# Reordered VectorE work and fewer semaphore waits in a gather and read-back stage

**Profiler page.** How to read it: one execution, slowest core, us unless ns; L and a number is a source line. 1 busy time by engine, 2 the same in 40 slices (tenths; PEclk the granted TensorE clock), 3 DMA queues, 4 the chain that set the end, 5 groups by cost and what they waited for, 6 DMA issues and landing times.

```text
span 3497.5 us, 47684 instructions
## 1 busy us (share of the span) xinstructions
PE 2555.0 (73%) x10701; PEld 1852.5 (53%) x10701; DVE 2307.0 (66%) x4510; ACT 1065.1 (30%) x3137; POOL 2584.1 (74%) x2706
## 2 busy tenths in 40 slices
PE   5676776676666766669999999995766665666677
PEld 4454543444444444458888888443444444444565
DVE  8977877776776777756767777785445455554455
ACT  3343333333333333335555555561000000000022
POOL 6777777777777777777777776676777777777775
PEclk8988888888899889889999999997988888887898
DMA  6554344444444444468888898453333333333343
GB/s 165 156 151 119 106 155 150 155 152 159 153 155 152 157 155 150 142 226 277 287 289 286 286 291 283 138 176 124 103 101 101 101 101 101 101 101 101 107 133 118
DMA packets 275040, 565.29 MB, mean 162 GB/s; under 512 B 55583, under 2 KB 121110, under 8 KB 274771
## 3 DMA queue, kind: packets, MB, share of 16 engines
q0 software_dynamic: 119808, 329.02, 30.6%
q1 hardware_dynamic: 146304, 223.88, 20.0%
q10 hardware_dynamic: 8660, 9.41, 0.8%
HBM read 419.19 MB, written 142.88 MB: 161 GB/s over the span
## 4 chain that ended last, share of the span: by engine, by line
POOL 44%; PE 24%; issue 20%; DMA 6%; DVE 4%; ACT 1%; DVEq 1%; SPq 0%; POOLq 0%; ACTq 0%
POOL arena L619 24%; POOL messages L547 12%; PE ps L1140 11%; POOL arena L541 8%; PE ps L952 7%; DMA messages<-arena 4%; PE ps L1072 3%; PE ps L1173 2%; DMA arena<-messages 1%; ACT arena L729 1%; PE ps L1101 1%; DVE ps L2002 1%; DVE ps L2001 1%; DVE arena L1758 0%; PE ps L1061 0%
## 5 line engine op out<-in xcount | busy, mean ns | idle before, releaser
L619 POOL DMA_INDIRECT arena<-x_table,wh x832 | 828.2, 995 | 263.8 <-issue 253.1
L547 POOL DMA_INDIRECT messages<-arena x832 | 823.1, 989 | 263.2 <-issue 229.2
L541 POOL DMA_INDIRECT arena<-in_x,arena x832 | 789.6, 949 | 295.2 <-issue 235.7
L1211 PE MATMUL ps<-arena 128*128 x2048 | 621.3, 461 | 387.9 <-SPq L495 387.5
L1211 PEld LDWEIGHTS ps<-arena 128*128 128x128 f32 x2048 | 452.7, 229 | 561.3 <-issue 488.7
L952 PE MATMUL ps<-arena 128*128 128x128 f32 x3328 | 451.0, 293 | 150.0 <-ACT arena L665 89.7
L952 PEld LDWEIGHTS ps<-arena 128*128 128x128 f32 x3328 | 426.5, 205 | 224.6 <-ACT arena L665 135.7
L729 ACT ACTIVATE arena<-ps,arena 128x256 f32<-128x256 f32 x832 | 326.5, 475 | 686.9 <-PE ps L1072 577.0
L1072 PE MATMUL ps<-arena 128*128 128x256 f32 x1664 | 475.2, 437 | 6.3 <-issue 3.6
L2174 DVE TENSOR_TENSOR node_a<-node_a,ps 128x256 f32 x256 | 107.5, 420 | 521.6 <-PE ps L1211 520.0
L665 ACT ACTIVATE arena<-arena 128x256 f32<-128x256 f32 x832 | 352.5, 494 | 226.4 <-DMA arena<-in_x,arena 226.1
(11 more groups left out here) (280 smaller groups left out, 3328.4 us busy)
## 6 DMA issues: line engine op xcount, KB each, us to landing
arena<-messages SPq DMA_DIRECT2D x464, 260.0 KB
arena<-in_x SPq DMA_DIRECT2D x304, 128.0 KB, 2.8
gate_rows<-arena SPq DMA_DIRECT2D x49, 384.0 KB, 2.9
arena<-gate_rows SPq DMA_DIRECT2D x49, 384.0 KB, 3.0
arena<-in_x,arena POOLq DMA_INDIRECT x832
messages<-arena POOLq DMA_INDIRECT x832, 2.6
arena<-x_table,wh POOLq DMA_INDIRECT x832, 2.8
arena<-in_x SPq DMA_DIRECT2D x48, 256.0 KB, 2.9
```

Source lines behind the costliest of these rows:

```text
L541: nc.gpsimd.indirect_dma_start(out=big[:, s, j, 0:D], out_offset=None, in_=x, in_offset=bass.IndirectOffsetOnAxis(ap=ids[:, j:j + 1], axis ...
L547: nc.gpsimd.indirect_dma_start(out=messages, out_offset=bass.IndirectOffsetOnAxis(ap=ids[:, j:j + 1], axis=0), in_=big[:, s, j, :], in_off ...
L619: nc.gpsimd.indirect_dma_start(out=last_rows[:, (g + 1) % LAST_ROWS, j * D:(j + 1) * D], out_offset=None, in_=x1_table, in_offset=bass.Ind ...
L1211: last = nc.tensor.matmul(ps[g % LAST_SUMS][:, 0:D], last_hot[h][:, j, :], last_rows[:, bass.ds(k, 1), j * D:(j + 1) * D].rearrange("p o d ...
```

**Timings so far.**

- time, median of 3: 3509.01 us
- profiled execution: its time, its span: 3499.24 us, 3497.5 us
- busy in the whole span: PE 73%, DVE 66%, ACT 30%, POOL 74%
- busy from 2000 to 2100 us: PE 97.75, DVE 71.29, ACT 55.40, POOL 73.83 us (79 gathers)
- granted TensorE clock, DMA share, same stretch: 1.00, 0.91, 292 GB/s
- one gather on POOL, of four per group: 0.95 us, and 0.30 us of issue before the next

**Computes.**

```python
def ref(feat, src, dst, iw, ow, ...):
    h = normalise_columns(feat)
    feat_in, feat_out = h @ W_in + b_in, h @ W_out + b_out
    a_in  = segment_sum(feat_in[src]  * iw[:, None], dst, num_segments=N)
    a_out = segment_sum(feat_out[dst] * ow[:, None], src, num_segments=N)
    ...   # gates, layer norm, a second layer with one more segment_sum over the edges
```

**Change tried.** Six waits go or are moved, the two copies of `keep` swap places, `hot_in` waits for an addition of VectorE instead of a matmul of TensorE, and `both(g)` has a new order. In `both`, `before`, `now` and `after` are the pairs of groups g-1, g and g+1; `add_half` adds one unit of a pair, and waits for VectorE's last addition only where `own` is true.

```diff
@@ keep (ScalarE)
+                    nc.scalar.activation(back_units..., pair[:, k, 2 * u:2 * u + 2, D + 1:D + 3], ACT.Copy)
                     need(act, S["back_kept"], 2 * q + u)
-                    nc.scalar.activation(back_ids..., pair[:, k, 2 * u:2 * u + 2, D + 3], ACT.Copy)
-                    nc.scalar.activation(back_units..., ACT.Copy).then_inc(S["back_kept"], 1)
+                    nc.scalar.activation(back_ids..., pair[:, k, 2 * u:2 * u + 2, D + 3], ACT.Copy).then_inc(S["back_kept"], 1)
@@ in_mm (TensorE)
                 pe.wait_ge(S["in_hot"], g + 1)
-                need(pe, S["in_added"], g - 1)
@@ hot_in (VectorE)
-            def hot_in(g, s, numbers):
-                need(dve, S["in_mm"], g - 1)
+            def hot_in(g, s, numbers, added=None):
+                if added:
+                    dve.wait_ge(S["back_added"], added)
+                else:
+                    need(dve, S["in_added"], g - 1)
@@ add_in (VectorE)
                 dve.wait_ge(S["in_mm"], g + 1)
-                need(dve, S["in_added"], g)
@@ in_end
+                dve.wait_ge(S["in_added"], hi * RING - 1)
@@ hot_back
                 dve.wait_ge(S["back_rel"], q + 1)
-                need(dve, S["back_mm"], 2 * (q - RING + 1))
@@ add_back
-            def add_back(q, k, u, w):
+            def add_back(q, k, u, w, own):
                 dve.wait_ge(S["back_mm"], 2 * q + u + 1)
-                need(dve, S["back_added"], 2 * q + u)
+                if own:
+                    need(dve, S["back_added"], 2 * q + u)
@@ both
             def both(g):
-                before, now, after = (pairs_of(n) for n in (g - 1, g, g + 1))
-                ahead = g == RING * FIRST
-                if len(now) > 1 and not ahead:
-                    rel_pair(now[1])
-                for n in range(2):
-                    if n < len(before):
-                        add_pair(before[n])
-                    if n == 0 and len(now) > 1 and not ahead:
-                        hot_pair(now[1])
+                behind, before, now, after = (pairs_of(n) for n in (g - 2, g - 1, g, g + 1))
+                two = len(now) > 1 and g > RING * FIRST
+                if before:
+                    add_half(before[0], 0, own=len(behind) > 1)
+                if g + 1 < NG_PLAIN:
+                    hot_in(g + 1, (g + 1) % RING, iota_ps, added=2 * before[0] + 1 if before else None)
+                if before:
+                    add_half(before[0], 1, own=g + 1 == NG_PLAIN)
+                if two:
+                    rel_pair(now[1])
+                    hot_pair(now[1])
+                if len(before) > 1:
+                    add_half(before[1], 0, own=not two)
+                if after:
+                    rel_pair(after[0])
                 if g % 2 == 0:
                     in_lows[:] = two_lows(g // RING, g % RING)
                 add_in(g, g % RING, in_lows[g % 2])
                 if after:
-                    rel_pair(after[0])
-                if g + 1 < NG_PLAIN:
-                    hot_in(g + 1, (g + 1) % RING, iota_ps)
-                if after:
                     hot_pair(after[0])
+                if len(before) > 1:
+                    add_half(before[1], 1, own=not after)
```

More of the change, by code:

```diff
@@ L764, in keep @@
                 for u in range(2):
+                    nc.scalar.activation(back_units[:, bass.ds(to[u], 1), :, :].rearrange("p o j k -> p (o j) k"),
+                                         pair[:, k, 2 * u:2 * u + 2, D + 1:D + 3], ACT.Copy)
                     need(act, S["back_kept"], 2 * q + u)
                     nc.scalar.activation(back_ids[:, bass.ds(units[u], 1), :].rearrange("p o j -> p (o j)"),
-                                         pair[:, k, 2 * u:2 * u + 2, D + 3], ACT.Copy)
-                    nc.scalar.activation(back_units[:, bass.ds(to[u], 1), :, :].rearrange("p o j k -> p (o j) k"),
-                                         pair[:, k, 2 * u:2 * u + 2, D + 1:D + 3], ACT.Copy).then_inc(S["back_kept"], 1)
+                                         pair[:, k, 2 * u:2 * u + 2, D + 3], ACT.Copy).then_inc(S["back_kept"], 1)
             back_units = back.rearrange("p (n j) k -> p n j k", j=2)
@@ L1908, in both, with add_half @@
                 if after:
-                    rel_pair(after[0])
-                if g + 1 < NG_PLAIN:
-                    hot_in(g + 1, (g + 1) % RING, iota_ps)
-                if after:
                     hot_pair(after[0])
+                if len(before) > 1:
+                    add_half(before[1], 1, own=not after)
             four, in_lows = [], []
-            def add_pair(q):
-                if q % 2 == 0:
+            def add_half(q, u, own):
+                if q % 2 == 0 and u == 0:
                     four[:] = windows(q // 2, range(4))
-                for u in range(2):
-                    add_back(q, q % RING, u, four[2 * (q % 2) + u])
+                add_back(q, q % RING, u, four[2 * (q % 2) + u], own)
             def hot_pair(q):
@@ L1948, in _ @@
             for q in pairs_of(NG_PLAIN - 1):
-                add_pair(q)
+                for u in range(2):
+                    add_half(q, u, own=True)
             with dve.If(general):
```

**Estimate beforehand.** The prediction took TensorE to pace the read-back stage, with GpSimd's 640 us floor close below. From 3509 us it took 10 us won and added 2 us for late loads: 3501 us, with 8 chances in 10 between 3487 and 3514 us.

**After the run.** Slower: a run takes 0.54% more time than it did.

| | before | changed |
|---|---|---|
| time, median | 3508.58 us (3502.96 to 3513.3, 10 runs) | 3528.32 us (3521.81 to 3534.49, 10 runs) |
| ratio to before | | 1.0054, 95% interval 1.0042 to 1.0065 |
| profiled execution: time, span | 3499.24, 3497.5 us | 3524.13, 3522.4 us |
| read-back stage, first `back_mm` to first matmul of the next stage | 1516.9 to 2195.5: 678.6 us | 1521.6 to 2213.2: 691.6 us |
| gathers started from 1600 to 2100 us | 384 | 373 |

The change makes the kernel slower by about 20 us.

A forecast was written before the change was run, and what follows sets the result against it.

The forecast's parts named there:

- Who paces the stage: Read-back stage, 1507 to 2193 us: TensorE paces it, 97.75 us busy in 100, about 5.26 us a two-pair group.
- GpSimd's floor of about 640 us: Read-back stage: GpSimd needs 4 x 1.25 = 5.0 us a group, 128 x 5.0 = 640 us, close below TensorE's pace.
- Work moved ahead of a load's wait: VectorE's order in the read-back stage: additions and in-group one-hots put ahead of a late load's wait win 10 us.
- take off 2 us for loads that are still late: Read-back stage: 2 us allowed for loads still late, after counting 10 of TensorE's 15 idle us as won.
- Size of the prize: Read-back stage: what can be won is TensorE's idle time, about 15 us from 1600 to 2180 us.
- The stated way to slower: VectorE's turn grows from 5.07 to about 5.4 us, passing TensorE's 5.26: 3524 us; slower by over 0.2% had chance 0.19.
- third wait on itself: VectorE in a two-pair group: three waits on its own results in the new order against two, by the forecast's count.
- flat price of 0.37 us: VectorE's waits on itself, read-back stage: about 0.37 us each, 77.4 us in 211 waits, hardly fewer after the change.
- What stands ahead of the stage: Start of the kernel: the first gathers run at GpSimd's pace and should not move.

**Why the prediction was wrong.**

**Outcome and main cause.** The forecast was 3501 us, within 3487 to 3514; the changed kernel takes 3528.32 us, 0.54% above before. The main cause is where the new order puts the second half of a group's second pair: at the very end of VectorE's turn, behind the next pair's subtraction, which waits for a load, and behind an addition and a set of one-hots. That half empties the PSUM bank that TensorE needs for the second unit of the next pair but one. With nothing but this half moved to the end, the kernel before goes to 3524.14 us, ratio 1.0059. With nothing but this half moved forward, the changed kernel goes to 3475.13 us, ratio 0.9916. So the rest of the change is worth about 31 us, and the late half costs more in the new order (about 1.4 points of ratio, 1.0054 against 0.9916) than in the old one (0.6 points). The two effects do not add up; why the half costs more in the new order was not tested.

**Who paces the stage: right for the kernel before, not for the changed one.** The forecast took TensorE as the pace-maker, before and after, with GpSimd's floor of about 640 us close below. In the kernel before TensorE's matmuls are 87.6% of the chain of work that ended last from 1600 to 2100 us, and loads 6.1%. In the changed kernel they are 54.8% and 26.4%. The late half closes a loop: TensorE finishes a pair and frees its load buffer, the next load lands in it, the subtraction, an addition and the one-hots follow, only then comes the half, and TensorE waits for that. In the stretch from 1951.06 to 1967.06 us this chain takes 16.0 us for three groups, 5.33 us each. The floor was right: with the half moved forward the stage takes 646.1 us, from its first read-back matmul on.

**Work moved ahead of a load's wait: right, but only half of the new order was looked at.** The step said that VectorE's wait for a late load holds up work that needs no load, and that putting the first pair's two additions and the in-group one-hots ahead of it wins 10 us. The direction is right. The new order with the half moved forward is about 26 us faster than the old order with the same new waits (3475.13 against 3500.95 us). With the new waits but the old order (3500.95 us) TensorE waited 10.7 us for the in-group one-hots, and that wait is gone in the new order. What failed is the sum's "take off 2 us for loads that are still late". The forecast never asked what the new order puts *behind* the next load's wait. That needed the same test, turned round: list every result that TensorE needs, and see whether a load's wait now stands ahead of it. In place of the 2 us TensorE waited 30.6 us from 1600 to 2180 us for this late half, where its wait for such an addition had been 4.6 us. In one turn of the changed kernel the half starts 5.29 us after its first half (1966.59 against 1961.30), and in the kernel before, at 1830.31, it starts 0.77 us after it:

```profile
1829.54 0.41 DVE L1891 TENSOR_TENSOR node_c<-node_c,ps 128x258 f32 x1
1830.31 0.42 DVE L1891 TENSOR_TENSOR node_c<-node_c,ps 128x258 f32 x1 [0.36 <-DVE node_c L1891]
```

The Trainium skill says in "PSUM — Partial Sum Buffer", section "Engine vs sequencer instructions", that the queues of VectorE, ScalarE and GpSimd are strict first-in first-out. The trace agrees: the half's matmuls were done at 1960.99 us, but it started only at 1966.59, after the 3.79 us wait in front of it in the queue.

**Size of the prize: too small.** The forecast took TensorE's listed idle time, 15 us, as all that could be won. Moving the half forward took 31 us off the time before (3475.13 against 3506.07 us in the same comparison). Busy time hid this. These lines give the stretch from 1600 to 2100 us (stretch, length, then busy us and instructions of PE, PEld, DVE, ACT, POOL, then clock, DMA share, GB/s), in the kernel before:

```profile
1600.00:2100.00 500.00, 485.32 (x2926) 431.42 (x2925) 353.41 (x887) 277.64 (x1077) 362.46 (x384) 1.00 0.89 287
```

in the changed kernel:

```profile
1600.00:2100.00 500.00, 472.02 (x2841) 418.73 (x2840) 348.92 (x863) 265.91 (x1050) 351.49 (x373) 1.00 0.88 279
```

and in the changed kernel with the half moved forward:

```profile
1600.00:2100.00 500.00, 499.85 (x3079) 457.28 (x3078) 378.55 (x937) 290.74 (x1139) 378.10 (x401) 1.00 0.92 301
```

From the first to the last, TensorE's busy time grows by 3.0% and its matmuls by 5.2%. Four gathers are a group, so a group takes 5.21 us (500 / 384 x 4), 5.36 us and 4.99 us. The last is GpSimd's own pace of 4 x 1.25 us. Over 128 groups 0.22 us less is 28 us. The forecast had the floor of 640 us in hand, next to a stage of 686 us (1507 to 2193). That distance would have shown the prize; TensorE's idle time did not.

**The stated way to slower: wrong cause, and near the size by luck.** The forecast's strongest rival was VectorE's turn growing from 5.07 to 5.4 us by a third wait on itself, with 3524 us. The turn got shorter instead. In the changed kernel, around the load's wait of 3.79 us, one turn goes from the addition at 1958.99 us to that at 1967.37 us; less the wait that is 4.59 us. VectorE's waits on itself, which the forecast took as hardly fewer, fell from 77.4 to 26.6 us in the stage. The step that failed is the flat price of 0.37 us for each such wait. It holds for an addition behind an addition; an addition and then the in-group one-hots, with the same kind of wait between them, leave 0.04 us (1951.29 plus 0.42 to 1951.75), in the changed kernel's timeline:

```profile
1951.29 0.42 DVE L1893 TENSOR_TENSOR node_c<-node_c,ps 128x258 f32 x1 [0.28 <-DVE node_c L1893]
1951.75 0.69 DVE L1520 TENSOR_TENSOR arena<-ps,arena 128x512 f32<-128x512 f32 x1
```

**What stands ahead of the stage: no loss, as forecast.** The forecast said that the first gathers should not move. Five kernels with the changed code there reach the first read-back matmul at 1513.4 to 1521.6 us, the kernel before at 1516.9. With all the new waits and the swapped copies but the old order, the kernel takes 3500.95 us, ratio 0.9984, interval 0.9971 to 0.9998.

**What stays open.** The load's wait ahead of the half and the work between that wait and the half add up. With the half right behind the subtraction the ratio is 0.9962, with it ahead of the subtraction 0.9916 to 0.9918, at the end of the turn 1.0054. The two kernels with it ahead of the subtraction run at GpSimd's pace, so how much the wait alone costs may be more than these ratios show. How much of the loss is TensorE's direct wait, and how much the later loads that follow from it, no run separates; the loop is read from the trace, and no run broke it in another way, as with more load buffers.

**What to carry to other kernels.**

When an in-order engine's work is reordered around a wait for data, make two lists: what the wait no longer holds up, and what it now holds up; the second decides as much as the first. Ask as well whether the new order closes a loop, in which the data waited for can only be fetched after work that now stands behind it. An instruction that empties a buffer for the pacing engine belongs ahead of every wait that it does not need itself, even at the price of a short wait on the instruction before it. Judge room for gain by finished work per microsecond against the next engine's floor, not by busy shares.

**What the runs showed of the hardware.**

- A wait of VectorE on its own last result has no single price. Two additions with such a wait start 0.77 us apart (1829.54 and 1830.31) with 0.36 us idle; an addition and one-hots with such a wait start 0.46 us apart with 0.04 us idle. Behind the two additions' wait lie register operations for the next address, 40 to 57 ns each in the trace; that they make the difference was not tried. The Trainium skill, in "VectorE: DVE Perf Modes", section "The DRAIN you can't avoid", tells of eight copies that took 13.88 us whether a semaphore followed each of them or only the last. For the additions here the measurement differs and decides: behind the addition at 1830.31 the next one, which does not wait for it, starts after 0.34 us, at 1830.65.
- TensorE at a modelled 97% busy (485.32 of 500 us, in the kernel before) still had room for 5.2% more matmuls in the same stretch at the same granted clock of 1.00 (2926, and 3079 with the half moved forward).
- The DMA engines carried 301 GB/s at a share of 0.92 with the half moved forward, and 287 GB/s at 0.89 in the kernel before.
